# Attention scores in four 32-row groups from two fp32r parts, with the causal mask added in VectorE's maximum

## The edit

Keys and queries are split into two fp32r parts, written directly to where they are used by ScalarE and VectorE, with no DMA. Four heads lie in four groups of 32 partitions; in a group, two heads share the 32 rows, and the query rows of the other head are zeroed by a parity factor. A quad is four heads, one to a PSUM bank, and three products of parts. VectorE adds the mask and takes the maximum in one instruction for each head and query tile. The exponential covers four heads at once. Quads of row scores use banks 4 to 7 for numbers 0, 2 and 4, and banks 0 to 3 otherwise; all scores use banks 0 to 3. The bias of the expert network's last product is added by GpSimd ahead of time and no longer by a matmul, and the key transposes are moved ahead of the fp8 stage. The split of the first weight matrix is cut in four pieces, put between the expert activations.

```diff
-PART_ROWS = ((0, 1, 2), (3, 4), (5,))
-KEY_ROWS = ((0, 3, 5), (1, 4), (2,))
-ROW_STEPS = (range(12), [*range(12), *range(13, 17)], [*range(3, 11), *range(17, 23)], range(3, 9))
-LAG = 7
+GROUPS = 4
+ROW_SLOTS = ((0, 1, 2, 3, 4, 5), (1, 3, 5, 7), (1, 3, 5, 7), (1, 3), (), ())
+PARTS = ((0, 0), (0, 1), (1, 0))
...
+        def first_bank(n):
+
+            return 4 if n in (0, 2, 4) else 0
...
-        SLOTS, STEPS = B + 2, H + LAG
+        SLOTS, STEPS = B + 2, 8
...
-                for n in range(3):
-                    sp.dma_start(qst[b % 3][KQ + n:KQ + n + 1, :, :], negT[H * n:H * (n + 1), :]).then_inc(neg_rows[b], 16)
+                for r in range(2):
+                    for i in range(GROUPS):
+                        to, frm = 32 * i + HD * (1 - r), GROUPS * (GROUPS * r + i)
+                        sp.dma_start(qst[b][to:to + 2, r, 1, :, :].bitcast(F32), negT[frm:frm + 4, :].bitcast(F32)).then_inc(neg_rows[b], 16)
...
+                        for kt in range(TB):
+                            last = where(prob[:, q % 2, :, S * kt:S * kt + P], [[0, GROUPS], [1, P]], 0, -1, ALU.is_ge, 0.0)
+                        last.then_inc(prob_done, 1)
...
+            def by_parity(to, frm, ones_between):
+
+                for r in range(2):
+                    last = nc.scalar.activation(to[:, r, 0, :, :].rearrange("p c s -> p (c s)"), frm, ACT.Identity,
+                                                bias=parity[:, 1 - r:2 - r] if ones_between else 0.0, scale=parity[:, r:r + 1])
+                return last
...
+                        nc.scalar.activation(prob[:, q % 2], PS[:, 0:GROUPS, 0:S + P], ACT.Exp, scale=ATT_SCALE).then_inc(exp_done, 1)
...
+            def low_parts(to, frm):
+
+                for r in range(2):
+                    last = nc.vector.scalar_tensor_tensor(to[:, r, 1, :, :].rearrange("p c s -> p (c s)"), frm, parity[:, r:r + 1],
+                                                          to[:, r, 0, :, :].rearrange("p c s -> p (c s)").bitcast(F32), ALU.mult, ALU.subtract)
+                return last
...
+            def max_quad(n):
+                c, r = divmod(n % 4, 2)
+                bank = first_bank(n)
                 dve.wait_ge(max_ps, n + 1)
...
+                for i in range(GROUPS):
+                    for t in range(TB):
+                        v = PS[:, bank + i, P * t:P * t + P * (t + 1)]
+                        last = nc.vector.tensor_tensor_reduce(v, v, caus2[:, S - P * (t + 1):S], 1.0, LOWEST, ALU.add, ALU.max,
+                                                              accum_out=rowm[:, n // 4 % 2, t, r, i, c:c + 1])
+                last.then_inc(max_done, 1)
...
-                nc.tensor.matmul(PS[:, 2, :].rearrange("p (t d) -> p t d", t=TB), ones[0:1, :], b3_s[:].unsqueeze(1).broadcast_to((1, TB, D)),
-                                 start=True, stop=False, skip_group_check=True)
...
+            def quad_products(left, right, columns, at):
+
+                for n, (k, q) in enumerate(PARTS):
+                    for i in range(GROUPS):
+                        rows = slice(32 * i, 32 * (i + 1))
+                        last = nc.tensor.matmul(PS[:, at + i, columns[0]:columns[1]], left(rows, k, q), right(rows, k, q),
+                                                start=(n == 0), stop=(n == 2))
+                return last
...
+                if n >= 6:
+                    pe.wait_ge(max_done, n)
+                    pe.wait_ge(exp_done, outputs[0])
+                elif n >= 2:
                     pe.wait_ge(max_done, n - 1)
...
+                for t in range(TB):
+                    last = quad_products(lambda rows, k, q: qst[b][rows, r, q, c, P * t:P * (t + 1)],
+                                         lambda rows, k, q: kst[rows, b, r, k, c, 0:P * (t + 1)], (P * t, P * t + P * (t + 1)), at)
                 last.then_inc(max_ps, 1)
...
+                if g == 0:
+                    pe.wait_ge(neg_rows[b], 2 * GROUPS * 16)
+                pe.wait_ge(max_done, rows_issued[0])
+                pe.wait_ge(exp_done, q)
+                outputs[0] = q + 1
+                for kt in range(TB):
+                    last = quad_products(lambda rows, k, q_: kst[rows, b, r, k, c, P * kt:P * (kt + 1)],
+                                         lambda rows, k, q_: qst[b][rows, r, q_, c, P * kt:S], (S * kt, S + P * kt), 0)
+                last.then_inc(score_ps, 1)
...
+                for j in range(STEPS):
+                    n = row_quad(s, j)
+                    if n is not None:
+                        row_scores(n)
+                        rows_issued[0] = n + 1
...
+                    if outs and j % 2 == 0:
+                        scores(4 * (s - 1) + j // 2)
+                    if outs and j in (2, 4, 6):
+                        values(4 * (s - 1) + j // 2 - 1)
+                    if res_slot:
+                        results(s - 3, 2 * j)
+                        results(s - 3, 2 * j + 1)
```

More of the change, by code:

```diff
@@ L125, in gated_blocks @@
         qxT = early[:, 2 * T * D:3 * T * D].rearrange("p (b c s) -> p b c s", b=B, c=C)
+        bias_s = vaug[:].rearrange("p t h d -> p (t h d)")[0:1, 3 * T * D // 2:3 * T * D // 2 + B * D].rearrange("p (b d) -> p b d", b=B)
+        bias_one = sbuf("bias_one", [1, P])[:]
         yT = sbuf("yT", [P, C, B * S])
+        quant_m = [a.rearrange("p (a s) -> p a s", s=C * S)[:, n, :] for a in (yT[:].rearrange("p c s -> p (c s)"), x1b[:].rearrange("p t d -> p (t d)"))
+                   for n in range(4)]
         hT = sbuf("hT", [P, 4, C * S])
@@ L146, in gated_blocks @@
         b2x = sbuf("b2x", [P, B])
[L148 to L161, removed]
+        kst = sbuf("kst", [P, B, 2, 2, C, S], F32R)
+        g_h, g_l = (sbuf(n, [P, M1, S], F32R) for n in ("g_h", "g_l"))
+        q_own = [sbuf(f"q_own{n}", [P, M1, S], F32R) for n in range(2)]
+        qst = [q[:].rearrange("p (r n c) s -> p r n c s", r=2, n=2) for q in (g_h, g_l, *q_own)]
         late = cx[:].rearrange("p t d -> p (t d)")
@@ L252, in key_bank, with row_quad, block_step @@
         def key_bank(b):
[L253 to L273, removed]
+            return (0, 6, 7, 1)[b]
+        def first_bank(n):
+            return 4 if n in (0, 2, 4) else 0
         def max_bank(b):
-            return (5, 6, 5, 0)[b]
+            return 3 if b == 0 else 7
         def result_bank(t):
-            return (5 if t < T - TB else 2) + t % TB * (1 if t < T - TB else 5)
-        SLOTS, STEPS = B + 2, H + LAG
[L288 to L306, removed]
+            return (5 if t < T - TB else 4) + t % TB * (1 if t < T - TB else 3)
+        SLOTS, STEPS = B + 2, 8
+        def row_quad(s, j):
+            if j in ROW_SLOTS[s]:
+                return sum(len(steps) for steps in ROW_SLOTS[:s]) + ROW_SLOTS[s].index(j)
+        def block_step(s, j):
+            return j - 1 if s == 2 else j
         @block.sync
@@ L418, in _ @@
             nc.gpsimd.memset(block_of[:], 1.0)
-            link(nc.gpsimd.memset(caus_b[:], 0.0))
-            where(caus_b[:], [[-1, P]], 0, 1, ALU.is_ge, MASK).then_inc(consts_b, 1)
+            link(nc.gpsimd.memset(caus2[:], 0.0))
+            where(caus_b, [[-1, P]], 0, 1, ALU.is_ge, MASK).then_inc(consts_b, 1)
             pool.wait_ge(consts_b, 1)
+            for b in range(B):
+                inverse_std(1, b)
+            pool.wait_ge(in_b3, 16)
+            pool.wait_ge(tanh_done, 1)
@@ new lines, in _ @@
+            link(nc.gpsimd.tensor_scalar(b3_s[:], b3_s[:], tg[:, 2:3], 0.0, ALU.mult, ALU.add))
+            for b in range(B):
+                pool.wait_ge(x1_done, b + 1)
+                if b == 0:
+                    pool.wait_ge(qx_done, B)
+                nc.gpsimd.tensor_tensor(tiles(x1b, b), tiles(x1, b), b3_s[:].unsqueeze(1).broadcast_to((P, TB, D)),
+                                        ALU.add).then_inc(x1b_done, 1)
+            pool.wait_ge(xatt_ps, B)
+            nc.gpsimd.memset(vaug[:, :, :, HD:2 * HD].rearrange("p t h d -> p (t h) d"), 1.0).then_inc(vones_done, 1)
@@ L445, in _ @@
             for s in range(SLOTS):
-                for i in range(STEPS):
-                    if 1 <= s <= B and 0 <= output_step(s, i) < H:
-                        u = H * (s - 1) + output_step(s, i)
-                        pool.wait_ge(exp_done, u + 1)
-                        diagonal = prob[:, u % NPROB, :].rearrange("p (a q) -> p a q", q=P)[:, 0:3:2, :]
-                        where(diagonal, [[0, TB], [1, P]], 0, -1, ALU.is_ge, 0.0).then_inc(prob_done, 1)
-                    if s == 1 and i in SECOND_WEIGHT_STEPS:
-                        second_low(SECOND_WEIGHT_STEPS.index(i))
+                for j in range(STEPS):
+                    if 1 <= s <= B and j % 2 == 0:
+                        q = GROUPS * (s - 1) + j // 2
+                        pool.wait_ge(exp_done, q + 1)
+                        for kt in range(TB):
+                            last = where(prob[:, q % 2, :, S * kt:S * kt + P], [[0, GROUPS], [1, P]], 0, -1, ALU.is_ge, 0.0)
```

(114 more changed lines are left out.)

348 lines of the change are left out of this document (131 added, 217 removed).

## The program it belongs to

```python
x = x + tanh(g_xattn[0]) * fp8_product(layernorm(x), ctx, mask)
x = x + tanh(g_ffn[0]) * expert_ffn(layernorm(x))
# the third block, where the change acts; key = value = ctx
q = layernorm(x).reshape(B, S, 16, 16).transpose(0, 2, 1, 3)   # B = 4, S = 256
scores = einsum('bhqd,bhkd->bhqk', q, k) * 16 ** -0.5
scores = where(key > query, -inf, scores)
p = exp(scores - scores.max(-1, keepdims=True))
x = x + tanh(g_xattn[1]) * (p / p.sum(-1)) @ v
x = x + tanh(g_ffn[1]) * top4_block_ffn(layernorm(x))
```

## Baseline

| what | value |
| --- | --- |
| median of three runs | 234.25 us |
| the profiled execution's own time | 236.41 us |
| its span on the core | 234.7 us |
| mean granted TensorE clock | 0.855 |
| TensorE matmuls busy | 180.6 us, 77%, 1491 instructions |
| TensorE weight loads busy | 127.4 us, 54% |
| VectorE busy | 145.4 us, 62%, 418 instructions |
| ScalarE busy | 107.7 us, 46%, 196 instructions |
| GpSimd busy | 81.2 us, 35%, 153 instructions |
| DMA moved | 14.41 MB in 10793 packets |

### One profiled run, no edit

One profiled execution on the slowest core, in us unless ns is written; L12 is line 12 of the kernel. 1 busy time (PEld: TensorE's weight loads), 2 busy tenths in 40 slices (PEclk: granted clock), 3 DMA queues, 4 the chain that ended last, 5 costly groups with the idle time before them and its releaser, 6 DMA issues.

```text
span 234.7 us, 4158 instructions
## 1 busy us (share of the span) xinstructions
PE 180.6 (77%) x1491; PEld 127.4 (54%) x1491; DVE 145.4 (62%) x418; ACT 107.7 (46%) x196; POOL 81.2 (35%) x153
## 2 busy tenths in 40 slices
PE   0029874847999458679857999979999699979994
PEld 0012452743545334236425665967869587869894
DVE  5979998571168666978616698646737353566311
ACT  0889758805056423405723553373363745440120
POOL 5740026000011300703960640573236644470342
PEclk9999999555599975556965697988999999999999
DMA  6790004899997994004036000000010000000001
GB/s 214 200 353 3 0 1 68 112 121 116 122 131 146 133 122 73 1 6 180 4 72 65 0 3 4 3 1 1 3 50 3 0 25 0 22 4 22 22 3 45
DMA packets 10793, 14.41 MB, mean 61 GB/s; under 512 B 2196, under 2 KB 8725, under 8 KB 10389
## 3 DMA queue, kind: packets, MB, share of 16 engines
q1 hardware_dynamic: 9589, 13.09, 31.8%
q10 hardware_dynamic: 1088, 1.05, 1.4%
q0 software_dynamic: 96, 0.01, 0.1%
HBM read 6.61 MB, written 1.05 MB: 33 GB/s over the span
## 4 chain that ended last, share of the span: by engine, by line
PE 44%; DVE 25%; ACT 11%; POOL 7%; issue 6%; DMA 3%; SPq 1%; POOLq 0%; DVEq 0%; ACTq 0%
PE PS L1253 6%; PE PS L1246 5%; PE PS L1147 5%; PE PS L1185 4%; PE PS L1144 4%; DVE negm L829 4%; PE PS L1171 3%; DMA swT_s<-prob 3%; PE PS L1103 2%; POOL g_l L464 2%; DVE bn L638 2%; ACT xn L479 2%; POOL prob L394 2%; PE PS L1219 2%; POOL W_l L442 2%
## 5 line engine op out<-in xcount | busy, mean ns | idle before, releaser
L602 ACT ACTIVATE prob<-PS 128x384 f32<-128x384 f32 x64 | 30.6, 490 | 41.5 <-PE PS L1172 40.2
L829 DVE TENSOR_REDUCE negm<-PS 128x2 f32<-128x512 f32 (+1 forms) x48 | 32.2, 687 | 15.8 <-PE PS L1147 15.6
L394 POOL TENSOR_SCALAR_AFFINE_SELECT prob<-prob 128x256 f32<-128x256 f32 x64 | 25.5, 408 | 33.0 <-ACT prob L602 32.7
L412 POOL TENSOR_TENSOR rstd<-vare,half_neg 128x2 f32<-128x2 f32 x16 | 11.2, 699 | 69.9 <-DVE vare L634 69.9
L464 POOL TENSOR_TENSOR g_l<-cx,g_h 128x256 fp32r<-128x256 f32 x32 | 23.6, 745 | 30.8 <-DVE g_h L923 30.8
L613 ACT ACTIVATE cx<-PS 128x256 f32<-128x256 f32 x32 | 12.3, 384 | 35.9 <-PE PS L1246 23.7
L1144 PE MATMUL PS<-caus_b,ident_b 128*128 128x256 bf16 (+1 forms) x48 | 20.5, 427 | 7.2 <-DVE negm L829 4.3
L1253 PE MATMUL PS<-W_h,g_h 128*128 128x256 f32 x64 | 21.6, 337 | 3.0 <-ACT cx L613 2.8
L923 DVE CAST g_h<-cx 128x256 fp32r<-128x256 f32 x32 | 10.7, 344 | 16.1 <-ACT cx L613 15.7
L1246 PE MATMUL PS<-wT_h,W_h 128*128 128x256 f32 x64 | 20.6, 322 | 0.0
L1147 PE MATMUL PS<-kst,swT_s 96*128 96x128 bf16 (+1 forms) x96 | 20.5, 337 | 0.0
(11 more groups left out here) (197 smaller groups left out, 432.1 us busy)
## 6 DMA issues: line engine op xcount, KB each, us to landing
kst<-prob SPq DMA_DIRECT2D x12, 256.0 KB, 8.6
swT_s<-in_swT SPq DMA_DIRECT2D x1, 2048.0 KB, 7.9
swT_s<-prob SPq DMA_DIRECT2D x12, 128.0 KB, 6.2
x<-in_W1T SPq DMA_DIRECT2D x1, 1024.0 KB, 24.1
x<-in_W2T SPq DMA_DIRECT2D x1, 1024.0 KB, 4.9
out<-x SPq DMA_DIRECT2D x8, 128.0 KB, 1.7
yT<-prob SPq DMA_DIRECT2D x6, 128.0 KB, 5.9
swT_s<-q3T SPq DMA_DIRECT2D x6, 128.0 KB, 4.5
```

The lines of the kernel that those rows point to most:

```text
L394: return nc.gpsimd.affine_select(out=ap, in_=ap, pattern=pattern, base=base, channel_multiplier=mul, compare_op=op, fill=fill)
L602: nc.scalar.activation(prob[:, u % NPROB, :], PS[:, 3 + u % 2, 0:S + P], ACT.Exp, scale=ATT_SCALE).then_inc(exp_done, 1)
L829: nc.vector.tensor_reduce(to, PS[:, n % 2, :].rearrange("p (h k) -> p h k", k=keys), AX.X, ALU.max, negate=True).then_inc(max_done, 1)
```

## Measured

The kernel now needs 19.8% more time.

The changed kernel takes 280.93 us (median of four runs, 280.13 to 281.28) against 234.5 us before (233.4 to 234.99). The ratio is 1.198, with a 95% interval of 1.193 to 1.203: slower by 46.4 us.

A forecast was written before the change was run, and what follows sets the result against it. It took the kernel as bound first by latency, then by TensorE, and summed 234 - 12 (ahead of first scores) + 9 + 11 + 2 - 4 (four attention slots) = 240 us, range 226 to 254.

The forecast's parts named there:

- for slot 1 9 us more: First attention slot with shared banks: 29 instead of 20 us behind its first score, +9 us.
- for slot 2 11: Second attention slot: 29 + 8 us for the hidden blocks against 26 before, +11 us.
- for slot 3 2: Third attention slot, with two pairs: 30 us against 28 before, +2 us.
- from slot 4 to the end 4 us less: Fourth attention slot, without row scores: about 22 us against 26 before, -4 us.
- The length of a pair: Scores, exponential, row scores, maximum and handovers in turn: 1.2 + 1.7 + 1.2 + 2.6 + 0.6 = 7.3 us, ten pairs.
- The maximum: Eight masked maxima of a quad on VectorE: about 2.6 us, where three reductions of 688 ns did it.
- The 12 us saved ahead: Ahead of first scores: row scores begin near 70 us instead of 82, first scores near 95 instead of 106.5.
- The stacking DMA: Ahead of the first row scores: the chain sits in this 6.78 us DMA; the change removes the stacking copies.
- The price of the clock: A TensorE idling in every pair may be held at its lower clock, pushing time upward; no size given.

## Afterwards

### Why the forecast had the side right and the size wrong

The forecast was 240 us, range 226 to 254, slower in 57 of 100 cases; the kernel takes 280.9 us. It forecast 6 us more than before, and the profiled spans show 44.8. The main cause of the loss is the one that it named: the row scores (for the maxima) and the scores (for the exponentials), each taken by quads of four heads, share four PSUM banks and wait for each other, so that the row scores, which lay beside the exponentials, now stand in the path. The loop runs in slots: slot 0 has row scores alone, slots 1 to 4 the scores of one sample each, with row scores of later samples in slots 1 to 3. Two measurements show it. With whole quads of row scores in banks of their own in slot 1, and no wait between the kinds, that slot took 24.0 instead of 33.6 us at the same work and clock (value products left out in both), and its first two quads of scores started 3.2 and 3.9 us before the next instead of 7.6. And with ten quads of row scores left out the changed kernel took 243.3 us, 37.6 less, while leaving out twelve quads' worth in the kernel before gave 7.2 us (5.3 to 9.0). Banks of their own were measured in slot 1 alone; the share of the other slots is argued from the same chain.

The steps that failed are terms of the sum. Cut at the first scores of each sample: 12 us less were forecast ahead of them, and 0.5 less was measured (106.2 against 106.6 us); for slot 1 9 us more against 14.5 (33.9, before 19.3 us); for slot 2 11 against 19.4 (47.4, before 28.0); for slot 3 2 against 6.6 (35.2, before 28.6); and from slot 4 to the end 4 us less against 4.8 more (56.9, before 52.1). The first and the last of these, a saving and a shortening that did not come, are 20 of the 39 us missing; the other three are 18.5.

- **The length of a pair came out, in part by luck.** A pair is one quad of scores and one of row scores. Forecast 7.3 us for scores, exponential, row scores and maximum one behind the other; measured 7.59: 1.57 + 1.46 + 1.69 + 2.64 and 0.23 of handovers. The maximum (2.6 forecast) came out right from a 421 ns pass over 128x256. TensorE's quads were put at 1.2 us and took about 1.6, since the granted clock was 0.52 there, near the lower of its two levels (1.2 GHz); at the higher one (2.4 GHz) they take 0.94. The two quads were put 0.9 us too short; an exponential put 0.2 us too long (1.7) and handovers put 0.4 us too long (0.6) hid most of it.
- **The 12 us saved ahead did not exist.** It was forecast that row scores begin near 70 us, once the first queries are split, and first scores near 95. TensorE works in order and comes to the row scores only behind the last mix of the expert stage, at 79.85 us, 2.4 us earlier than before. The stacking DMA that headed the chain there had run beside the expert stage, and TensorE waited 2.07 us for it, so its 6.78 us were no measure of what it held up. The timeline of the kernel before:

```profile
82.26 0.58 PE L1144 MATMUL PS<-caus_b,ident_b 128*128 128x512 bf16 x1 [2.07 <-DMA swT_s<-prob]
```

  The timeline of the changed kernel:

```profile
76.76 1.97 PE L1029 MATMUL PS<-w_s,yT 128*128 128x256 f32 x8 [1.00 <-DVE yT L725]
...
79.85 0.96 PE L1061 MATMUL PS<-kst,g_h 32*128 32x128 f32 x24
...
91.88 1.66 PE L1061 MATMUL PS<-kst,g_h 32*128 32x128 f32 x24 [2.80 <-DVE q_own L600]
...
99.49 5.33 SPq L289 DMA_DIRECT2D g_h<-negT  x8
...
106.16 1.55 PE L1061 MATMUL PS<-g_h,kst 32*128 32x256 f32 x24 [4.99 <-DMA g_h<-negT]
```

  The gap between 79.85 and 106.16 us, 26.3 us, was estimated well (25); in it the fourth quad waits for the last query split to 91.88, and eight row DMAs, issued one by one, take 6.7 us. The bias matmuls that were removed (5.4 us busy before) had shortened next to nothing: the last residual of the expert stage starts at 78.83 us against 78.97.
- **Other work in the same order was left out of the sum.** Slot 1 was put at 29 us; four pairs are 30.4, and with the last values and the two output transposes it is 33.9. Slot 2 was put at 29 us up to its hidden products and took 38.2, and its hidden products 9.1 instead of 8: one of its pairs is 12.1 us long (147.61 to 159.70), because the block logits wait for a split of the features that VectorE does only behind the maximum, and the next scores wait behind the logits on TensorE. From the timeline of slot 2:

```profile
157.04 0.38 PE L1166 MATMUL PS<-wr_h,wT_h 128*128 128x16 f32 x1 [4.50 <-DVE wT_l L797]
...
159.70 1.55 PE L1061 MATMUL PS<-g_l,kst 32*128 32x256 f32 x24
```

- **The last slots did not get shorter.** Forecast 4 us less in slot 4, which has no row scores; the kernel before had none there either, and TensorE had no less to do. In the stretch from 215.4 to 243.5 us it is busy 24.61 us (23.10 before), and the stretch is 2.6 us longer. The stretch behind it, 2.1 us longer, has no attention scores in it: TensorE is busy 17.52 us (16.18 before) at a granted clock of 0.92 (1.00 before). Whether the exponential of four heads in one piece costs something in slot 4 was not tried.
- **The price of the clock** was named as a push upward and not put in the sum. Matmuls that nobody reads, put in TensorE's gaps of slots 1 and 2, raised the granted clock to 0.81 in slot 1 and to 1.00 in the first 13 us of slot 2, and brought 8.2 us back (272.7 us); a pair took 6.25 us at the full clock. The Trainium skill, "TensorE: Matmul & The Clock Gate", section "What's actually happening", says that the throttled state is the default and that activity releases it; this case agrees in these stretches. It does not in two others: the clock was 0.56 in the 21 us that followed, with TensorE busy 17.5 of them, and 0.50 in slot 1 with quads cut in halves, with TensorE busy 29.33 of 30.80 us; there the measurement decides.
- **The price of masking in the maximum**: with plain reductions and no mask the kernel took 273.7 us, 7.2 us less.

In the sum: of the 44.8 us between the profiled spans, 34.4 are gone when ten quads of row scores are left out (span 245.1 us). In the two stretches behind the first scores it is 37.5 (30.0 + 7.5), and 3.1 came back elsewhere. The 8.2 us of the clock and the 7.2 us of the masking instruction are in part terms of the same chain, not to be added to it. The 10.4 us that remain lie for 7.1 behind the second sample's first hidden product, where that run took 66.5 us, the changed kernel 64.1 and the kernel before 59.4; their cause is open.

### What to carry to other kernels

Before two streams of work are put in the same PSUM banks, write down which engines empty them: if one goes to ScalarE and the other to VectorE, the waits that shared banks need put the stages one behind the other, as here, where a pair cost all four of them, 7.6 us. Wider pieces (four heads in four banks instead of one in one) save instructions and take the second set of banks away, so count banks before instructions. Take what a wait saves from where the next work could start, behind all that stands ahead of it on its engine, and not from the length of the transfer at the head of the chain. And before a stretch is put at less time, look whether its busiest engine has less to do there.

### What had not been expected of the hardware

- With the quads cut into halves of two row groups TensorE was busy 29.33 of 30.80 us in slot 1, mostly with products of 32 rows, and its granted clock was 0.50; with whole quads and 128-row matmuls that nobody reads put between them it was 0.81 at 21.63 of 28.30 us busy. The two stretches had the same products otherwise. The kernel before behaves alike on a smaller scale: it had 0.75 with its row scores and 0.50 without them in the same stretch.
- Half as many products in half as many row groups took 1.2 to 1.3 us from start to start, against 1.3 to 1.4 for 24 products in four groups at the same granted clock of 0.50: packing two groups instead of four nearly doubles TensorE's time for the same result.
- The instruction that adds the mask and takes the maximum is followed by one that reads the accumulator (140 ns), which lies beside the next; from start to start a head costs 0.63 us, 0.25 for 128x128 and 0.38 for 128x256.
